# All four experts of the first mixture inside the attention block, mixed by diagonal products

## The chip, the cores and the metric

The kernel runs on one core of one Trainium2 chip. The metric is the device time of one execution in microseconds (us), the median of several runs.

## What is computed

3125 nodes with 256 features pass through four stages with residual sums: a graph network with three max-pooling layers, a mixture of four experts routed by a graph attention, a mean-pooling (SAGE) layer, and a mixture of sixteen experts. The change touches the second stage:

```
h = LN(x) @ W_gat                                   # [3125, 4 heads * 4 experts]
e = leaky_relu(a_src[src] + a_dst[dst], 0.2)        # 32768 edges + self loops, 4 heads
alpha = softmax of e over the edges into dst
scores = mean over heads of LN(segment_sum(h[src] * alpha) + b_gat)      # [3125, 4]
top2, w = softmax of the two largest scores
for ei in range(4):
    g = where(top2_index == ei, w, 0).sum(-1)
    out += g * (gelu(LN(x) @ W1[ei] + b1[ei]) @ W2[ei] + b2[ei])         # W1 256x512, W2 512x256, fp32
x = x + out
```

The experts' outputs don't depend on the scores; only the gates `g` do. A node uses two of the four.

## The kernel before

Nodes lie in 25 tiles of 128 partitions (`NT` = 25, the last one partly filled). `state` holds x, `pong` the normalised x, `ping` and `acc` are buffers of the same size [128, 25, 256]. The stages are blocks that follow each other, with a barrier of all engines between two of them.

`attention` first writes 25 tiles of projected rows to a DRAM table (`gat_table`, indirect DMAs of GpSimd, L2142), and gathers them back in another order (`own`, L2147). Then comes the edge loop: 19 turns of 4 quarters, 76 quarters in all. In each quarter SyncE fetches a slot list (L2127, L2128), GpSimd issues 4 indirect gathers of 128 rows (`att_rows`, L2156), VectorE computes the running maximum (L2209 to L2219), ScalarE one exponential (L2170), and VectorE adds the weighted rows to the tile's running sums (L2221 to L2234). GpSimd may be up to four quarters ahead (`s_used`). TensorE does nothing. Each wait in this loop is a `hold`: a wait and a count on a second semaphore. Behind the loop the sums are scattered and read back in node order (L2161, L2131), and VectorE makes the scores.

`route` (r0) finds the two best experts, the gates, and for every node and choice its place in a list sorted by expert. `run_experts` (e0) scatters `pong` twice to `sorted_x` in DRAM by these places (50 indirect DMAs, L2439), and works through it in units of 256 rows that belong to one expert: 4 transposes (L2485), 8 products up (L2494), 4 Gelu activations of 128x256 (L2528), 8 products down (L2504), 2 sums with the bias (L2548), store. A table load of ScalarE (`ACT_TABLE_LOAD`) stands ahead of an activation whose function may not be in the loaded table. `combine` (c0) gathers the two results of each node (50 indirect DMAs, L2598), adds them with their gates to `state` (L2650), normalises it into `ping` (L1896 to L1927), scatters `ping` to the table of the next layer (25 indirect DMAs, L2591) and clears `acc`. The SAGE layer begins with L1273. The second mixture uses the same three functions (r1, e1, c1) and isn't changed.

## Time and profile before

| | us |
|---|---|
| median of 3 runs | 3528.98 (3525.94 to 3530.23) |
| profiled execution, its own time | 3517.7 |
| its span | 3515.6 |
| edge loop of `attention`, 76 quarters | 1853 to 2231 |
| route r0 | 2277.5 to 2295.3 |
| run_experts e0 | 2295.3 to 2562 |
| combine c0, until SAGE begins | 2562 to 2671.5 |

The page of the profile, its parts 1 and 2:

```profile
PE 1829.5 (52%) x14394; PEld 1570.2 (45%) x14402; DVE 1738.7 (49%) x4728; ACT 668.1 (19%) x1230; POOL 1860.1 (53%) x1988
## 2 busy tenths in 40 slices
PE   2262002499869885878510000009914997359950
...
DVE  7368554476657876998503444301134665201125
ACT  0130000386620001010100111004322111013320
POOL 0467766477757765655157777550065772320036
PEclk9595555799989997999655555559957998579985
```

Each digit is the busy share of 88 us in tenths; PEclk is the granted clock of TensorE (9 is full speed, 2.4 GHz; 5 is half of it, 1.2 GHz). Columns 21 to 26 are the attention: PE is at 0 or 1, GpSimd at 5 to 7, VectorE at 0 to 4. Column 27 is the routing and the scatter, 28 and 29 are the experts with PE at 9, and 30 is mostly the combine with PE at 1.

### The profile page before, as it was taken

What the parts mean: (1) busy time and instruction counts of PE and PEld (TensorE: products, weight loads), DVE (VectorE), ACT (ScalarE), POOL (GpSimd) and SP (SyncE); (2) the same over time, 40 slices, a digit from 0 to 9 for tenths busy, and PEclk for the clock granted to TensorE, in tenths of its full rate; (3) what the DMA queues carried; (4) which work ended last, traced back from release to release, by engine and by line L of the source; (5) the groups of instructions that cost most, each with busy time, mean ns of one, the idle gap of its engine ahead of it and who ended that gap; (6) DMA issues with size and microseconds to landing.
All of it is one profiled execution on the core that took longest, in us unless ns stands there. A gap on an engine that the chain in (4) does not pass through costs nothing. (4 is left out here: it accounts for less than half of the span.)

```text
span 3515.6 us, 49117 instructions
## 1 busy us (share of the span) xinstructions
PE 1829.5 (52%) x14394; PEld 1570.2 (45%) x14402; DVE 1738.7 (49%) x4728; ACT 668.1 (19%) x1230; POOL 1860.1 (53%) x1988
## 2 busy tenths in 40 slices
PE   2262002499869885878510000009914997359950
PEld 1262002387758774767410000008804886248840
DVE  7368554476657876998503444301134665201125
ACT  0130000386620001010100111004322111013320
POOL 0467766477757765655157777550065772320036
PEclk9595555799989997999655555559957998579985
DMA  0312002477665555444101111032235653134422
GB/s 8 104 36 33 7 6 63 138 219 202 189 183 164 159 155 152 145 126 130 37 8 11 10 10 10 8 108 85 85 94 180 177 173 87 66 130 132 133 78 81
DMA packets 314425, 344.75 MB, mean 98 GB/s; under 512 B 92214, under 2 KB 274282, under 8 KB 314244
## 3 DMA queue, kind: packets, MB, share of 16 engines
q1 hardware_dynamic: 220724, 177.83, 17.0%
q0 software_dynamic: 75840, 147.61, 16.1%
q10 hardware_dynamic: 17680, 17.04, 1.6%
q8 instruction: 96, 1.57, 0.2%
q14 instruction: 85, 0.70, 0.1%
HBM read 258.10 MB, written 84.19 MB: 97 GB/s over the span
## 5 line engine op out<-in xcount | busy, mean ns | idle before, releaser
L1570 PE MATMUL mix_got<-mix_parts,mix_onehot 128*128 128x256 bf16 x5625 | 676.5, 281 | 117.4 <-issue 32.1
L1367 POOL DMA_INDIRECT mix_rows<-table,residue x549 | 544.5, 992 | 254.6 <-DVE acc L1634 136.0
L1570 PEld LDWEIGHTS mix_got<-mix_parts,mix_onehot 128*128 128x128 bf16 x5625 | 564.3, 101 | 215.6 <-issue 75.3
L2156 POOL DMA_INDIRECT att_rows<-gat_table,att_slots x304 | 286.8, 943 | 97.7 <-issue 85.1
L190 POOL DMA_INDIRECT slot_table_f<-src_f,slot_i_f x256 | 277.5, 1084 | 115.4 <-issue 76.8
L2548 DVE TENSOR_TENSOR e_y<-e_down,e_b 128x256 f32<-128x256 f32 x122 | 51.8, 425 | 563.3 <-PE e_down L2504 527.0
L2322 PE MATMUL r_ahead<-r_work,after 128*128 128x100 f32 (+1 forms) x4 | 2.4, 716 | 525.2 <-DVEq L2359 525.2
L1618 DVE TENSOR_TENSOR acc<-mix_got,acc 128x1024 f32<-128x1024 f32 (+1 forms) x210 | 232.7, 1108 | 81.6 <-PE mix_got L1570 67.7
L1634 DVE TENSOR_TENSOR acc<-acc,mix_rows 128x256 f32<-128x256 f32 x549 | 229.2, 423 | 76.3 <-DMA mix_rows<-table,residue 47.4
L2595 POOL MEMSET c_zero_row<- 1x256 f32 x2 | 0.6, 301 | 492.5 <-POOLq L84 492.5
L2494 PE MATMUL e_up<-e_turned,e_w 128*128 128x256 f32 x976 | 228.8, 389 | 16.3 <-issue 13.2
L2322 PEld LDWEIGHTS r_ahead<-r_work,after 128*128 128x128 f32 x4 | 1.0, 310 | 525.4 <-DVEq L2359 525.4
L1367 POOL DMA_INDIRECT sage_rows<-table,residue x183 | 185.4, 1013 | 69.2 <-issue 39.7
L2504 PE MATMUL e_down<-e_w,e_hidden 128*128 128x256 f32 x976 | 220.8, 379 | 0.0
L1562 PE MATMUL sage_got<-sage_parts,sage_onehot 128*128 128x256 bf16 x1875 | 218.9, 276 | 2.4 <-DVE sage_parts L1600 2.4
L2494 PEld LDWEIGHTS e_up<-e_turned,e_w 128*128 128x128 f32 x976 | 190.2, 196 | 46.0 <-issue 18.9
L1562 PEld LDWEIGHTS sage_got<-sage_parts,sage_onehot 128*128 128x128 bf16 x1875 | 186.0, 99 | 30.9 <-DVE sage_parts L1600 2.7
L2504 PEld LDWEIGHTS e_down<-e_w,e_hidden 128*128 128x128 f32 x976 | 180.7, 190 | 22.0
L1519 PE MATMUL mix_product<-mix_w,mix_turned 128*128 128x256 f32 x600 | 167.7, 429 | 39.8 <-ACT mix_turned L1439 29.0
L1622 DVE SCALAR_TENSOR_TENSOR acc<-mix_got,no_source,acc 128x256 f32<-128x256 f32 x375 | 156.4, 478 | 21.7 <-PE mix_got L1570 11.3
L2528 ACT ACTIVATE e_hidden<-e_up,e_b 128x256 f32<-128x256 f32 x244 | 113.6, 475 | 237.4 <-PE e_up L2494 236.2
L1519 PEld LDWEIGHTS mix_product<-mix_w,mix_turned 128*128 128x128 f32 x600 | 123.2, 216 | 67.1 <-ACT mix_turned L1439 37.4
(502 smaller groups left out, 3243.3 us busy)
## 6 DMA issues: line engine op xcount, KB each, us to landing
mix_onehot<-kept SPq DMA_DIRECT2D x350, 128.0 KB, 2.7
kept<-mix_onehot SPq DMA_DIRECT2D x175, 128.0 KB
sage_onehot<-kept SPq DMA_DIRECT2D x175, 128.0 KB, 2.6
e_rows<-sorted_x ACTq DMA_DIRECT2D x65, 256.0 KB, 2.7
e_w<-in_L_ffn_w_dram SPq DMA_DIRECT2D x32, 512.0 KB, 4.3
sorted_x<-e_y SPq DMA_DIRECT2D x61, 256.0 KB
mix_source<-chosen SPq DMA_DIRECT2D x90, 128.0 KB, 4.2
sorted_x<-zeros SPq DMA_DIRECT2D x8, 1408.0 KB
```

What stands on the lines that cost most here:

```text
L190: pool.indirect_dma_start(self.slot_table.rearrange("p (n o) -> (p n) o", o=1), bass.IndirectOffsetOnAxis(ap=self.slot_i[:, t:t + 1], axis=0),
L1367: pool.indirect_dma_start(rows[:, i % RING, :], None, table[:, :], bass.IndirectOffsetOnAxis(ap=slots[:, at:at + 1], axis=0)).then_inc(s_r ...
L1519: last = nc.tensor.matmul(product[:, i % 2, :], turned[:, q % 2, e * P:(e + 1) * P], w_sb[:, e, :], start=(e == 0), stop=(e == KC - 1))
L1562: last = nc.tensor.matmul(got[:, b, j, :], onehot[:, u % UNITS, j * P:(j + 1) * P], parts[:, part, t, :], start=False, stop=False, skip_gr ...
L1570: last = nc.tensor.matmul(got[:, b, j, :], onehot[:, u % UNITS, j * P:(j + 1) * P], parts[:, part, t, :], start=(m == 0 and part == 0), st ...
L1618: dve.tensor_tensor(mine, got[:, n % BANKS, 0:width, :], mine, op).then_inc(s_max, 1)
L1622: last = dve.scalar_tensor_tensor(out=acc[:, t, :], in0=got[:, n % BANKS, j, :], scalar=empty[:, g, t:t + 1], in1=acc[:, t, :], op0=ALU.ad ...
L1634: dve.tensor_tensor(acc[:, t, :], acc[:, t, :], rows[:, i % RING, :], op).then_inc(s_acc, 1)
L2156: pool.indirect_dma_start(rows[:, r, :], None, gat_table[:, :], bass.IndirectOffsetOnAxis(ap=slots[:, quarter, s:s + 1], axis=0)).then_inc ...
L2494: t = nc.tensor.matmul(up[:, m, 0:UNIT], w1_sb[:, b, c, m * P:(m + 1) * P], turned[:, c, :], start=(c == 0), stop=(c == 1))
L2504: t = nc.tensor.matmul(down[:, h, 0:C], hidden[:, m, h * P:(h + 1) * P], w2_sb[:, b, m, :], start=(m == 0), stop=(m == M - 1))
L2528: act.activation(hidden[:, m, :], up[:, m, 0:UNIT], func, bias=b1_sb[:, b, m:m + 1]).then_inc(s_hid, 1)
```

## The change

The products of the experts are moved into the attention block. There TensorE computes all four experts for all nodes, in pairs of tiles: a job is one pair and one expert (52 jobs, 100 halves of 128 rows). ScalarE's exponentials are now interleaved with the Gelu activations, VectorE's quarters with the additions of the bias (`evacuate`). How many of them come behind which quarter is fixed in the code by `evacuated` and `activated`: 18 halves (and the activations of 10 jobs) ahead of the loop, the other 82 in the next 62 quarters, one or two per quarter. The first 18 turns are written out in full, with plain waits in place of `hold`; the last turn stays a loop. All weights are loaded at the start of the block, behind a store of `state` to DRAM (`saved`), because the result of the fourth expert takes its buffer. `dense_gates` replaces `route` and gives a gate for each of the four experts (zero for two of them). `mix_experts` replaces `combine`: ScalarE multiplies the identity by each gate (100 diagonal matrices), TensorE sums the four experts' tiles through them (100 products), VectorE adds `state` read back from `saved`. `run_experts` isn't called for this mixture any more: its scatter, its store and the gather are gone. GpSimd, not VectorE, clears `acc`. The sorting of the edges is changed in one constant, which makes the number of turns at least 19, the number it has with this input.

The diff, without `dense_gates` (the first 14 and the gate instructions of `route`, two multiplications and a sum, all [128, 25, 4] or smaller) and the declarations:

```diff
+WOVEN = 18
+EARLY, LATE = 0.18, 62
...
-                chain.link(dve.tensor_scalar(L.ends[:, NT:NT + 1], L.ends[:, NT - 1:NT], unit - 1.0, float(L.per_turn), ALU.add, ALU.max))
+                chain.link(dve.tensor_scalar(L.ends[:, NT:NT + 1], L.ends[:, NT - 1:NT], unit - 1.0, float(L.per_turn if L.halves else L.per_turn * (WOVEN + 1)), ALU.add, ALU.max))
...
+    E, M = EXPERTS0, w1.shape[2] // P
+    jobs = [(v, e) for v in range((NT + 1) // 2) for e in range(E)]
+    pairs = [min(2, NT - 2 * v) for v in range((NT + 1) // 2)]
+    halves = [(u, h) for u, (v, e) in enumerate(jobs) for h in range(pairs[v])]
+    half_no = {uh: k for k, uh in enumerate(halves)}
+    hidden_work = [(u, m) for u in range(len(jobs)) for m in range(M)]
+
+    def evacuated(quarter):
+
+        return min(len(halves), int(len(halves) * (EARLY + (1.0 - EARLY) * (quarter + 1) / LATE)))
+
+    def activated(quarter):
+
+        return min(len(hidden_work), M * (halves[evacuated(quarter) - 1][0] + 2))
...
+            sp.dma_start(saved.rearrange("(t p) c -> p t c", p=P), ys[E - 1][:, :, :]).then_inc(s_saved, 16)
+            for e in range(E):
+                sp.dma_start(w1_sb[:, e, :, :], w1[e, :, :].rearrange("(k p) n -> p k n", p=P)).then_inc(s_weights, 16)
+                sp.dma_start(w2_sb[:, e, :, :], w2[e, :, :].rearrange("(k p) n -> p k n", p=P)).then_inc(s_weights, 16)
+                sp.dma_start(b1_sb[:, e, :], b1[e, :, :]).then_inc(s_weights, 16)
+                sp.dma_start(b2_sb[:, e, :], b2[e:e + 1, :].to_broadcast([P, C])).then_inc(s_weights, 16)
...
+            n = sp.value_load(turns[0:1, 0:1], min_val=WOVEN + 1, max_val=most_turns)
...
+            sp.wait_ge(s_weights, 64 * E)
...
+            def turn_over(v):
+                if v > 0:
+                    pe.wait_ge(s_turn, v)
+                for h in range(pairs[v]):
+                last.then_inc(s_flip, 1)
+
+            def rise(u):
+                v, e = jobs[u]
+                if e == 0:
+                    pe.wait_ge(s_turn, v + 1)
+                for m in range(M):
+                    if u > 0:
+                        pe.wait_ge(s_hid, M * (u - 1) + m + 1)
+                    for c in range(2):
+                        last = nc.tensor.matmul(up[:, m, 0:pairs[v] * P], w1_sb[:, e, c, m * P:(m + 1) * P],
+                                                turned[:, v % 2, c, 0:pairs[v] * P], start=(c == 0), stop=(c == 1))
+                    last.then_inc(s_up, 1)
+
+            def fall(u):
+                v, e = jobs[u]
+                for h in range(pairs[v]):
+                    k = half_no[(u, h)]
+                    if k >= 3:
+                        pe.wait_ge(s_y, k - 2)
+                    for m in range(M):
+                        if h == 0:
+                            pe.wait_ge(s_hid, M * u + m + 1)
+                        last = nc.tensor.matmul(down[:, k % 3, 0:C], hidden[:, u % 2, m, h * P:(h + 1) * P], w2_sb[:, e, m, :],
+                                                start=(m == 0), stop=(m == M - 1))
+                    last.then_inc(s_down, 1)
+
+            turn_over(0)
+            pe.wait_ge(s_weights, 64 * E)
+            rise(0)
+            for u, (v, e) in enumerate(jobs):
+                if e == 1 and v + 1 < len(pairs):
+                    turn_over(v + 1)
+                if u + 1 < len(jobs):
+                    rise(u + 1)
+                fall(u)
...
+            def copy_turned(v):
+                act.wait_ge(s_flip, v + 1)
+                act.activation(turned[:, v % 2, :, 0:pairs[v] * P], flipped[:, :, 0:pairs[v] * P], ACT.Copy).then_inc(s_turn, 1)
+
+            def activate(u, m):
+                v, e = jobs[u]
+                if m == 0 and e == 2 and v + 1 < len(pairs):
+                    copy_turned(v + 1)
+                act.wait_ge(s_up, M * u + m + 1)
+                if u >= 2:
+                    act.wait_ge(s_down, half_no[(u - 2, pairs[jobs[u - 2][0]] - 1)] + 1)
+                act.activation(hidden[:, u % 2, m, 0:pairs[v] * P], up[:, m, 0:pairs[v] * P], ACT.Gelu, bias=b1_sb[:, e, m:m + 1]
+                               ).then_inc(s_hid, 1)
...
+            act.wait_ge(s_weights, 64 * E)
+            copy_turned(0)
+            done = 0
+            while done < activated(-1):
+                activate(*hidden_work[done])
+                done += 1
+            for quarter in range(WOVEN * QUARTERS):
+                act.wait_ge(s_exp_go, quarter + 1)
+                act.activation(p[:, :, :], below[:, :, :], ACT.Exp).then_inc(s_exp, 1)
+                while done < activated(quarter):
+                    activate(*hidden_work[done])
+                    done += 1
+            with act.Fori(0, act.snap(n - WOVEN, min_val=1, max_val=most_turns)) as q:
                 for b in range(QUARTERS):
-                    hold(act, s_exp_go, QUARTERS * q + b + 1, s_pa)
+                    hold(act, s_exp_go, QUARTERS * q + WOVEN * QUARTERS + b + 1, s_pa)
...
+            def evacuate(k):
+                u, h = halves[k]
+                v, e = jobs[u]
+                dve.wait_ge(s_down, k + 1)
+                if e == E - 1 and v + h == 0:
+                    dve.wait_ge(s_saved, 16)
+                dve.tensor_tensor(ys[e][:, 2 * v + h, :], down[:, k % 3, 0:C], b2_sb[:, e, :], ALU.add).then_inc(s_y, 1)
+
+            dve.wait_ge(s_weights, 64 * E)
+            done = 0
+            while done < evacuated(-1):
+                evacuate(done)
+                done += 1
...
+            def at_once(sem, value):
+                dve.wait_ge(sem, value)
+
...
+            n = dve.value_load(turns[0:1, 0:1], min_val=WOVEN + 1, max_val=most_turns)
+            for q in range(WOVEN):
                 for quarter in range(QUARTERS):
-                    hold(dve, s_slots[quarter], 32 * q + 32, s_pv)
-                    t = dve.value_load(tiles[0:1, quarter:quarter + 1], min_val=0, max_val=NT)
-
...
+                    take(q, quarter, at_once)
+                    while done < evacuated(QUARTERS * q + quarter):
+                        evacuate(done)
+                        done += 1
+                chain.restart()
+            dve.wait_ge(s_y, len(halves))
+            with dve.Fori(0, dve.snap(n - WOVEN, min_val=1, max_val=most_turns)) as rest:
+                for quarter in range(QUARTERS):
+                    take(rest + WOVEN, quarter, held)
                 chain.restart()
             link(dve.tensor_scalar(total[:, :, :], total[:, :, :], 1e-16, None, ALU.add))
             link(dve.reciprocal(inv[:, :, :], total[:, :, :]))
@@ -2260,6 +2398,173 @@
             link(dve.tensor_tensor(natural[:, :, :], natural[:, :, :], over(att[:, 4, :], HE), ALU.add))
...
+def mix_experts(nc, const, name, ys, dense, saved, x, out, perm, acc, table):
+
+    E = EXPERTS0
+    groups = [(t, min(GROUP, NT - t)) for t in range(0, NT, GROUP)]
+    with ExitStack() as ctx:
...
+        def _(sp):
+            for t0, n in groups:
+                sp.dma_start(given[:, t0:t0 + n, :], saved[t0 * P:(t0 + n) * P, :].rearrange("(t p) c -> p t c", p=P)).then_inc(s_given, 16)
+            sp.wait_ge(s_zero, 1)
+            sp.dma_start(table[PAD_ROW:PAD_ROW + 1, :], zero_row[:, :]).then_inc(s_pad, 16)
+            sp.wait_ge(s_pad, 16)
...
+        @block.gpsimd
+        def _(pool):
+            pool.memset(zero_row[:, :], 0.0).then_inc(s_zero, 1)
+            for t0, n in groups:
+                pool.wait_ge(s_out, t0 + n)
+                for t in range(t0, t0 + n):
+                    pool.indirect_dma_start(table[:, :], bass.IndirectOffsetOnAxis(ap=perm[:, t:t + 1], axis=0),
+                                            out[:, t, :], None).then_inc(s_table, 16)
+                for t in range(t0, t0 + n):
+                    pool.memset(acc[:, t, :], 0.0).then_inc(s_cleared, 1)
+            pool.wait_ge(s_cleared, NT)
+            pool.wait_ge(s_table, 16 * NT)
...
+            for i, (t0, n) in enumerate(groups):
+                if i >= 2:
+                    pe.wait_ge(s_sum, i - 1)
+                for u in range(n):
+                    pe.wait_ge(s_diag, t0 + u + 1)
+                    for e in range(E):
+                        last = nc.tensor.matmul(mixed[:, i % 2, u, :], diag[:, i % 2, u, e, :], ys[e][:, t0 + u, :],
+                                                start=(e == 0), stop=(e == E - 1))
+                    last.then_inc(s_mix, 1)
...
+        def _(act):
+            def spread(i):
+                t0, n = groups[i]
+                if i >= 2:
+                    act.wait_ge(s_mix, t0 - GROUP)
+                for u in range(n):
+                    for e in range(E):
+                        last = act.activation(diag[:, i % 2, u, e, :], const["ident"][:, :], ACT.Copy, scale=dense[:, t0 + u, e:e + 1])
+                    last.then_inc(s_diag, 1)
...
+            def apply(i):
+                t0, n = groups[i]
+                act.wait_ge(s_apply, i + 1)
+                for u in range(n):
+                    act.activation(out[:, t0 + u, :], x[:, t0 + u, :], ACT.Identity, bias=shift[:, i % 2, u:u + 1],
+                                   scale=inverse[:, i % 2, u:u + 1]).then_inc(s_out, 1)
+
+            spread(0)
+            spread(1)
+            for i in range(len(groups)):
+                finish(i)
+                if i + 2 < len(groups):
+                    spread(i + 2)
+                apply(i)
+
+        @block.vector
+        def _(dve):
+            chain = Chain(dve, s_ch)
+            link, mark = chain.link, chain.mark
+            for i, (t0, n) in enumerate(groups):
+                tiles = slice(t0, t0 + n)
+                dve.wait_ge(s_mix, t0 + n)
+                if i == 0:
+                    dve.wait_ge(s_given, 16 * len(groups))
+                link(dve.tensor_tensor(x[:, tiles, :], mixed[:, i % 2, 0:n, :], given[:, tiles, :], ALU.add))
+                dve.sem_inc(s_sum, 1)
+                for u in range(n):
+                    mark(dve.bn_stats(stats[:, i % 2, u, :], x[:, t0 + u, :]))
+                chain.wait()
+                for u in range(n):
+                    mark(dve.bn_aggr(mean_var[:, i % 2, u, :], stats[:, i % 2, u, :]))
+                chain.wait()
+                dve.sem_inc(s_go, 1)
+                dve.wait_ge(s_sqrt, i + 1)
+                link(dve.reciprocal(inverse[:, i % 2, 0:n], inverse[:, i % 2, 0:n]))
+                link(dve.scalar_tensor_tensor(out=shift[:, i % 2, 0:n], in0=mean_var[:, i % 2, 0:n, 0], scalar=-1.0,
+                                              in1=inverse[:, i % 2, 0:n], op0=ALU.mult, op1=ALU.mult))
+                dve.sem_inc(s_apply, 1)
...
-        attention(nc, const, "att", narrow, f_att_src, f_att_dst, f_bgat, f_ln_g, f_ln_b, slot_table_f, block_tile_f,
-                  turns_f, perm_f, gat_table, agg, scores, edges_sent, list_b.T, perm, perm_ab)
-        route(nc, const, "r0", scores, EXPERTS0, place, store_at, gates, units)
-        run_experts(nc, const, "e0", EXPERTS0, f_w1, f_b1, f_w2, f_b2, ACT.Gelu, pong, store_at, sorted_x, cleared, units)
-        combine(nc, const, "c0", sorted_x, place, gates, pong, state, ping, perm, acc, tables[3])
+        with ExitStack() as held:
+            ys = [ping, acc, held.enter_context(nc.sbuf_tensor("third_y", [P, NT, C], F32)), state]
+            attention(nc, const, "att", narrow, f_att_src, f_att_dst, f_bgat, f_ln_g, f_ln_b, slot_table_f, block_tile_f,
+                      turns_f, perm_f, gat_table, agg, scores, edges_sent, list_b.T, perm, perm_ab, pong, f_w1, f_b1, f_w2, f_b2, ys, saved)
+            dense_gates(nc, const, "r0", scores, dense)
+            mix_experts(nc, const, "c0", ys, dense, saved, state, ping, perm, acc, tables[3])
```

## Rows read from the trace of the kernel before

**Rows 1.** Windows: us; busy PE, PEld, DVE, ACT, POOL; PEclk, DMA share, GB/s

```profile
1853.00:2231.00 378.00, 0.00 (x0) 0.00 (x0) 159.85 (x1064) 42.16 (x96) 281.89 (x299) 0.50 0.11 10
2277.00:2295.00 18.00, 1.17 (x4) 0.93 (x4) 13.77 (x73) 1.51 (x2) 0.16 (x1) 0.50 0.00 0
2295.00:2365.00 70.00, 1.09 (x4) 0.72 (x4) 0.00 (x0) 0.00 (x0) 47.99 (x50) 0.50 0.38 131
2365.00:2562.00 197.00, 192.99 (x936) 169.39 (x936) 22.10 (x52) 77.38 (x142) 0.00 (x0) 0.99 0.26 83
2562.00:2671.00 109.00, 0.00 (x0) 0.00 (x0) 40.34 (x115) 21.53 (x37) 74.04 (x76) 0.51 0.29 90
```

**Rows 2.** Timeline ahead of the loop: start, us, engine, line, [idle before <-releaser]

```profile
1771.43 0.33 SPq L2119 DMA_DIRECT2D gat_table<-att_blank  x1
1842.48 0.27 DVE L2189 TENSOR_TENSOR att_inv<-att_own 128x104 f32<-128x104 f32 x1 [65.37 <-DMA att_own<-gat_table,perm_f]
```

**Rows 3.** The windows view of PE alone: us, busy, PEclk, DMA share, GB/s

```profile
160.00:175.00 15.00, 10.15 (x275) 0.88 1.00 314
1560.00:1570.00 10.00, 5.79 (x50) 1.00 0.55 153
1735.00:1768.00 33.00, 31.67 (x150) 0.50 0.00 0
```

**Rows 4.** The waits of the edge loop: total us, times, longest us

```profile
DVE att_e L2209 <- DMA att_rows<-gat_table,att_slots: 119.7, 58, 9.4
POOL att_rows L2156 <- issue: 84.4, 277, 0.3
```

**Rows 5.** Timeline of the edge loop: first instructions of two quarters, one table load

```profile
1903.51 0.17 DVE L2209 TENSOR_TENSOR att_e<-att_rows,att_own 128x16 f32<-128x16 f32 x1 [1.43 <-DMA att_rows<-gat_table,att_slots]
1907.76 0.17 DVE L2209 TENSOR_TENSOR att_e<-att_rows,att_own 128x16 f32<-128x16 f32 x1 [1.47 <-DMA att_rows<-gat_table,att_slots]
...
2054.87 1.28 ACT L2170 ACT_TABLE_LOAD   x1 [4.63 <-DVEq L2218]
2056.53 0.23 DVE L2221 TENSOR_TENSOR att_ph<-att_rows,att_p 128x64 f32<-128x64 f32 x1 [1.50 <-ACT att_p L2170]
```

**Rows 6.** Timeline of products and activations, in the third pooling layer and the experts

```profile
1329.03 3.39 PE L1519 MATMUL mix_product<-mix_w,mix_turned 128*128 128x256 f32 x8 [0.69 <-ACT mix_turned L1439]
...
2377.60 1.79 ACT L2528 ACTIVATE e_hidden<-e_up,e_b 128x256 f32<-128x256 f32 x4
...
2544.12 3.62 PE L2494 MATMUL e_up<-e_turned,e_w 128*128 128x256 f32 x16
...
2550.05 0.42 DVE L2548 TENSOR_TENSOR e_y<-e_down,e_b 128x256 f32<-128x256 f32 x1 [5.19 <-PE e_down L2504]
2551.47 3.62 PE L2494 MATMUL e_up<-e_turned,e_w 128*128 128x256 f32 x16
```

**Rows 7.** Timeline: first instruction of the routing and of the block behind it

```profile
2277.51 0.26 DVE L2338 TENSOR_REDUCE r_best<-scores 128x25 f32<-128x100 f32 x1 [1.15 <-PEq L84]
2295.26 0.27 SPq L2469 DMA_DIRECT2D e_primed<-in_L_ffn_b_dram  x1
```

**Rows 8.** Lines and timeline: nearest pieces for the mixing, and the mixture's end

```profile
L1618 DVE TENSOR_TENSOR acc<-mix_got,acc 128x1024 f32<-128x1024 f32 x180 | 220.0, 1222 | 63.8 <-PE mix_got L1570 52.8 <-DVE ping L1687 2.5 <-DVE mix_mean_var L1659 2.5
...
L1354 POOL MEMSET acc<- 128x256 f32 x50 | 13.5, 329 | 0.0
...
L1896 DVE BATCH_NORM_STATS2 c_stats<-state 128x6 f32 (+1 forms) x25 | 8.9, 414 | 0.2
...
1746.63 1.66 ACT L2034 ACTIVATE gat_turned<-gat_flipped 128x256 f32<-128x256 f32 x4 [3.35 <-PE gat_flipped L2004]
...
2583.88 2.07 ACT L1927 ACTIVATE ping<-state,c_shift,c_inverse  x4 [0.81 <-DVEq L1920]
...
2661.97 0.96 POOL L2591 DMA_INDIRECT table<-ping,perm  x1 [0.30 <-issue]
2671.49 0.89 SPq L1273 DMA_DIRECT2D sage_here<-table  x2
```

172 lines of the change are left out of this document (132 added, 40 removed).

## Prediction

> **What bounds the kernel now.** I first cut the second stage into its parts with the windows view [rows 1]. The edge loop takes 378 us with TensorE at 0 and its granted clock at 0.50; the reader should see that GpSimd is busy 282 of them and VectorE 160. Behind it stand 18 us of routing, 70 us that are only a scatter by GpSimd, 197 us in which TensorE is busy 193 at a clock of 0.99, and 109 us of gathering and adding. These four run one after another, 394 us from the first instruction of the routing to the first of the next layer [rows 7, 8]. Who bounds the loop is in its waits [rows 4]: GpSimd never idles for more than 0.3 us at once, always for its own issue, while VectorE waits 119.7 us in 58 quarters for gathered rows. So GpSimd sets the pace, 378 / 76 = 5.0 us a quarter, and VectorE's own chain is shorter: where it has fallen behind, a quarter takes it 1907.76 - 1903.51 = 4.25 us [rows 5]. That leaves 0.75 us of cover for anything added to VectorE. ScalarE's exponential is inside that chain.
>
> **What goes.** The 394 us from route to SAGE, whole. Before is 3517.7 us in the profiled execution, which is 11.3 us (0.3%) under the median shown; I add these 11 us at the end.
>
> **Ahead of the loop.** The new chain is: store `saved` and load the weights, then 10 jobs, then VectorE goes on. From the code: 3.3 MB of `state`, 4 x 1.05 MB of weights and 0.5 MB of broadcast biases, 8.0 MB. Whole tiles moved at 314 GB/s with the DMA engines full [rows 3] and at 131 GB/s where nothing pressed them [rows 1]. I take 300, since nothing else loads the queues here: 27 us and 2 for landing, from 1771 [rows 2] to 1800. The bounds are 26 and 61 us. Then TensorE: a unit of 16 products and 4 transposes takes 2551.47 - 2544.12 = 7.35 us [rows 6]; the change transposes once for four jobs, so I take 7.0 us a job. VectorE's 18 halves need 10 jobs up and 9 down, 9.5 x 7.0 = 66.5, plus 3.4 for the cold start (4 such products took 3.39 us at the low clock [rows 6], half of that at the high one) and 0.6 for the last addition: 1870.5. VectorE began here at 1842.5, having waited 65 us for gathers [rows 2], which now hide the first part. So **+28 us**, from +20 (no cold start, jobs at 6.5) to +62 (slow weights). GpSimd's two series of gathers run under it and are not touched; its loop gathers wait for VectorE.
>
> The Trainium skill ("DMA: Bandwidth & Descriptors", "Anatomy of one DMA — SWDGE (gpsimd) path") fits a DMA as 2.0 us plus its bytes at 436 GB/s; an estimate by that page has the weights there after 20 us, 9 us earlier. The fastest row here shows 314 GB/s, and I go by the row.
>
> **In the loop, 62 quarters with added work.** On VectorE, per quarter: its chain of 4.25 us, less the counts of six `hold`s and the register arithmetic of their loop values. No row shows these alone; they lie in the gap of 1.47 us ahead of L2209 [rows 5], so the gain is between 0 and 1.0; I take 0.4, a gap of about 13 small instructions losing a third: 3.85. Then 82 additions of 128x256, 0.42 us each [rows 6], 0.45 with issue: 37 us in all. Then the table. Gelu and Exp alternate on ScalarE. The load stands behind the wait for VectorE's maximum: it started when L2218 released it, and L2221 then waited 1.50 us where it otherwise waits 0.23 [rows 5]. Listing `activated` gives 42 quarters with a Gelu behind the exponential, so 42 times a load of 1.28 before the next exponential lies on VectorE's chain: 54 us (the load to Gelu is beside it). Sum: 62 x 3.85 + 37 + 54 = 330 us. TensorE needs 42 x 7.0 = 294, GpSimd 62 x 5.0 = 310, ScalarE 42 x (2.56 + 1.79) [rows 5, 6] + 14 = 197. The three chains meet once in three quarters: where two jobs come in successive quarters, the second quarter's addition waits for products that began one Gelu behind the last exponential (1.28 + 0.45 + 3.45 + 1.73 + 0.2 = 7.1 us behind it; VectorE is there after about 6.7). 20 such meetings at 0.4 add 8: 338 us, 5.45 a quarter. The bounds are 310 (GpSimd) and 62 x 6.3 = 390 (each quarter waits for such a meeting). TensorE is busy 294 of 338, 87%; 58% busy with wide products kept it at clock 1.00 in the window from 1560 [rows 3], so I price it at the high clock.
>
> The last 14 quarters have no additions, and GpSimd is four quarters ahead by then: 10 x 3.85 + 4 x 4.25 + 1.28 = 57 us, where GpSimd's ten remaining quarters are 50. I take 57. The loop is 395 instead of 378: **+17 us**, from -11 to +69. `dense_gates` keeps about 20 small linked instructions of the 18 us [rows 1, 7] and none of the chain over 25 tiles: **7 us** (5 to 10).
>
> **The mixing.** `given`, 3.3 MB at 300 GB/s, is there after 14 us; VectorE's first group then needs 1.22 for the sum and 4 x 0.41 for statistics [rows 8] and some 0.5 for the rest: 17.4. The root with its table load: 19. From there ScalarE bounds a group of four tiles: 16 diagonals, 4 normalisations (2.07 [rows 8]), a root and waits (0.6). No row shows a 128x128 copy with a scale; 256 columns without one take 1.66 / 4 = 0.42, with two operands 2.07 / 4 = 0.52 [rows 8], so half the columns lie between 0.25 and 0.45; 0.35 is the middle. A group is 5.6 + 2.07 + 0.6 = 8.3 us; TensorE's 16 products are 6.9, GpSimd's four scatters and four clears 4 x 1.26 + 4 x 0.33 = 6.4 [rows 8]. Four full groups, then 6.5 for the two that have little or no spreading left: 19 + 33 + 6.5 = 58.7; GpSimd's last full group 6.4; from the last scatter's issue to SAGE 9.5, as in 2661.97 to 2671.49 [rows 8]. Together **75 us** (62 with short diagonals and a quick `given`, 105 with TensorE at the low clock).
>
> **Sum.** -394 + 28 + 17 + 7 + 75 = -267. 3517.7 - 267 = 3250.7, and with the 11 us 3262.
>
> **The rivals.**
> (a) The evacuation waits for products in each job's quarter, not once in three quarters. For it: each job passes ScalarE, TensorE and VectorE in one fixed order, and an exponential can't overtake a Gelu. Against it: the code is a job ahead. Price: half of a job's down products, 1.7 us, in 42 quarters, +71: 3333.
> (b) The weights come at 131 GB/s: +34: 3296.
> (c) Exp and Gelu share a table: nothing is switched, and the loop falls to GpSimd's 310: -28: 3234. The trace doesn't refute it; it shows loads before Exp and before Gelu, but at the start of loop bodies.
> (d) A switch costs VectorE twice: ScalarE is still busy with the load to Gelu and the Gelus when the next maximum is ready, or has to empty first. A second 1.28 us in 42 quarters is 54: 3316. Against it: L2221 waited only 1.27 us longer with a load [rows 5], and from one exponential to the next there are 4 us for a load and four Gelus of 3.1. That load followed an idle ScalarE, though. The Trainium skill ("ScalarE: Activation LUTs", "What ACT_TABLE_LOAD costs") puts 1380 ns of drain beside each load; an estimate by it is 42 x 1.38 = 58 us. Its section "Table sets: the hidden batching unit" has Exp and Gelu in different sets, which speaks against (c).
> (e) Slower than before: TensorE stays at 1.2 GHz. In the projection ahead of the attention it was busy 31.7 of 33 us and the clock stayed at 0.50 [rows 3], so being busy is not enough; its products were 16 columns wide. At 0.85 a product [rows 6] a job is 13.8 us. Ahead of the loop +62; the loop is then TensorE's, 42 x 13.8 = 580 for 338, +242; the mixing +30. Together +334: 3596. It decides the sign once TensorE does four fifths of its added work at the low clock (267 / 334). Against it: the experts' products have the same shape and had 0.99 [rows 1].
>
> **How the numbers follow.** My forecast has 0.60, its own range 3235 to 3290; (a) 0.16, (b) 0.08, (c) 0.04, (d) 0.05, (e) 0.03; 0.04 is left for a cost that I don't see. The range from 3232 to 3350 takes in the forecast, (a), (b), (c) and (d), less their tails, together 0.8. About 0.2% is what a measurement of this kernel can tell from no change. Faster 0.96, same 0.01, slower 0.03.
>
> **What would show it.** In the profile after: VectorE's first instruction behind the gathers (`att_inv`) at about 1870; the first product up at about 1800; 42 table loads to Exp; quarters of 5.4 us in the first 62 and 4.1 behind; TensorE over 80% busy with clock 1.00 from about 1890; 75 us from the end of the gates to SAGE, ScalarE the busiest. Wrong would be: VectorE waiting for TensorE on `att_down` by more than 30 us in the loop (a), a clock under 0.9 there (e), no table loads (c), or a mixing that waits for `given` or for TensorE all through.

## The result and the profile after

| | before | after |
|---|---|---|
| median, us | 3527.46 (3521.30 to 3530.23, 4 runs) | 3229.12 (3224.10 to 3234.01, 4 runs) |
| profiled execution, its span | 3515.6 | 3222.4 |

The ratio is 0.9156, 95% interval 0.9137 to 0.9176: 298 us less. The prediction said 3262 us, with a range from 3232 to 3350, so the time lies 3 us below the range. Cut at the same instructions, the two profiled executions differ like this:

| stretch | before | after | difference | predicted |
|---|---|---|---|---|
| until the attention block starts | 1769.15 | 1771.65 | +2.5 | 0 |
| block start to `att_inv`, ahead of the loop | 73.3 | 101.4 | +28.1 | +28 |
| `att_inv` to the end of the edge loop | 390.0 | 390.4 | +0.4 | +17 |
| from there to the gates | 45.0 | 45.7 | +0.7 | 0 |
| gates | 17.75 | 6.5 | -11.25 | -11 |
| experts and combine, now the mixing | 376.2 | 67.0 | -309.3 | -301 |
| SAGE to the end | 844.1 | 839.7 | -4.4 | 0 |
| sum | 3515.6 | 3222.4 | -293.2 | -267 |

These are the same cuts in the profile after. The windows view (us; busy PE, PEld, DVE, ACT, POOL; PEclk, DMA share, GB/s) answers to [rows 1], stage by stage:

```profile
1771.00:1803.00 32.00, 1.08 (x4) 0.71 (x4) 2.77 (x5) 0.52 (x1) 17.81 (x22) 0.50 0.79 258
1803.00:1873.00 70.00, 69.78 (x317) 61.05 (x318) 7.51 (x18) 22.81 (x45) 30.14 (x32) 0.96 0.05 7
1884.00:2194.00 310.00, 287.19 (x1330) 246.66 (x1330) 165.40 (x949) 190.41 (x324) 234.41 (x249) 0.98 0.13 11
2194.00:2262.00 68.00, 0.00 (x0) 0.00 (x0) 29.56 (x197) 4.31 (x15) 47.30 (x51) 0.53 0.13 10
2309.00:2316.00 7.00, 0.00 (x0) 0.00 (x0) 4.88 (x20) 1.75 (x3) 0.26 (x1) 0.50 0.00 1
2316.00:2383.00 67.00, 45.46 (x200) 39.11 (x200) 21.46 (x71) 44.37 (x133) 30.88 (x51) 0.83 0.29 98
```

First come 32 us of transfers, with the DMA engines 79% busy. Then 70 us in which TensorE never stops. In the loop's first 62 quarters TensorE is busy 287 of 310 us at a clock of 0.98, and still the loop is as long as before. The timeline has the cuts themselves: the end of the transfers and `att_inv` (answering to [rows 2]), the first and last instruction of the gates (to [rows 7]), the mixing's first sum, its last scatter and the start of SAGE (to [rows 8]):

```profile
1803.22 9.01 PE L2217 MATMUL att_up<-att_turned,att_w 128*128 128x256 f32 x28 [30.43 <-ACT att_turned L2248]
1873.06 0.26 DVE L2309 TENSOR_TENSOR att_inv<-att_own 128x104 f32<-128x104 f32 x1
...
2309.24 0.26 DVE L2439 TENSOR_REDUCE r_best<-scores 128x25 f32<-128x100 f32 x1 [1.35 <-PEq L86]
2315.74 0.30 POOL L2491 MEMSET c_zero_row<- 1x256 f32 x1 [20.04 <-POOLq L86]
2328.17 1.23 DVE L2554 TENSOR_TENSOR state<-c_mixed,c_given 128x1024 f32<-128x1024 f32 x1 [13.29 <-DMA c_given<-saved]
2377.16 0.97 POOL L2495 DMA_INDIRECT table<-ping,perm  x1 [0.17 <-issue]
2382.70 0.88 SPq L1275 DMA_DIRECT2D sage_here<-table  x2
```

The end of the loop is the one multiplication of `att_mixed` by `att_inv`, found in the tile view of `att_mixed` before and after:

```profile
L2239 DVE TENSOR_TENSOR att_mixed<-att_mixed,att_inv x1: 592/592/592, 2232.5 to 2232.5; 128x416 f32<-128x416 f32 x1
```

```profile
L2377 DVE TENSOR_TENSOR att_mixed<-att_mixed,att_inv x1: 593/593/593, 2263.5 to 2263.5; 128x416 f32<-128x416 f32 x1
```

2232.5 - 1842.5 and 2263.5 - 1873.1 are 390.0 and 390.4 us. The experiments are measured by this pair below.

The waits of the 314 us from 1880 (total us, times, longest us) answer to [rows 4]:

```profile
DVE att_e L2328 <- DMA att_rows<-gat_table,att_slots: 79.0, 51, 9.6
POOL att_rows L2190 <- issue: 71.0, 233, 0.3
...
DVE third_y L2299 <- PE att_down L2230: 8.6, 5, 3.5
...
DVE att_ph L2340 <- ACT att_p L2269: 2.1, 5, 0.8
```

GpSimd still waits only for its own issue, and VectorE still waits 79 us for gathered rows. Not all of that is cover that is left: 9.6 us are the loop's first wait, and each of the other 50 holds a gap of some 0.54 us that stands there without a wait too (run one), so about 42 us are left. It waits for products 28 us in 24 times (8.6, 7.5, 6.9 and 5.0 us ahead of the additions into the four results), and for the exponential 2.1 us in all, although 42 loads of the Exp table lie in this stretch. The last line is where the prediction failed first. The timeline of ScalarE shows why:

```profile
2000.06 1.28 ACT L2257 ACT_TABLE_LOAD   x1
2001.35 1.57 ACT L2257 ACTIVATE att_hidden<-att_up,att_b 128x256 f32<-128x256 f32 x4
2002.94 1.28 ACT L2269 ACT_TABLE_LOAD   x1
2005.50 0.22 ACT L2269 ACTIVATE att_p<-att_below 128x20 f32<-128x20 f32 x1 [1.28 <-DVEq L2337]
```

The load for the next exponential starts at 2002.94, as soon as the Gelus end; only then does ScalarE wait for VectorE's maximum, 1.28 us. In the loop body of the kernel before, the load came behind that wait [rows 5]. Whether the loop body or the activation ahead decides the place, no run tells apart.

### The profile page after: what moved, and what is told of

It is laid out like the page before. It is cut to its first block and busy times, and to the rows that moved or that the text cites. A ratio compares the mean times of both kernels' runs of the same rounds, so it can differ in the third digit from the quotient of the medians.

```text
span 3222.4 us, 48879 instructions
## 1 busy us (share of the span) xinstructions
PE 2047.0 (64%) x15339; PEld 1753.6 (54%) x15340; DVE 1734.1 (54%) x4679; ACT 789.1 (24%) x1472; POOL 1767.7 (55%) x1912
## 5 line engine op out<-in xcount | busy, mean ns | idle before, releaser
L2217 PE MATMUL att_up<-att_turned,att_w 128*128 128x256 f32 (+1 forms) x832 | 191.0, 384 | 55.7 <-ACT att_turned L2248 30.4
L2217 PEld LDWEIGHTS att_up<-att_turned,att_w 128*128 128x128 f32 x832 | 156.7, 197 | 84.2 <-DMA att_b<-in_L_ffn_b_dram 30.8
L2853 DVE TENSOR_TENSOR e_y<-e_down,e_b 128x256 f32<-128x256 f32 x70 | 29.7, 425 | 318.4 <-PE e_down L2809 271.7
L1521 PE MATMUL mix_product<-mix_w,mix_turned 128*128 128x256 f32 x600 | 168.3, 430 | 40.9 <-ACT mix_turned L1441 28.1
L2230 PE MATMUL att_down<-att_w,att_hidden 128*128 128x256 f32 x800 | 181.2, 379 | 1.2 <-ACT att_hidden L2257 1.2
L2230 PEld LDWEIGHTS att_down<-att_w,att_hidden 128*128 128x128 f32 x800 | 151.6, 190 | 22.0 <-DVE third_y L2299 1.6
L2799 PE MATMUL e_up<-e_turned,e_w 128*128 128x256 f32 x560 | 132.5, 392 | 13.1 <-issue 11.6
L2799 PEld LDWEIGHTS e_up<-e_turned,e_w 128*128 128x128 f32 x560 | 109.8, 197 | 31.1 <-issue 15.4
L2809 PE MATMUL e_down<-e_w,e_hidden 128*128 128x256 f32 x560 | 126.7, 379 | 0.0
```

What stands on the lines that cost most here:

```text
L1521: last = nc.tensor.matmul(product[:, i % 2, :], turned[:, q % 2, e * P:(e + 1) * P], w_sb[:, e, :], start=(e == 0), stop=(e == KC - 1))
L2217: last = nc.tensor.matmul(up[:, m, 0:pairs[v] * P], w1_sb[:, e, c, m * P:(m + 1) * P], turned[:, v % 2, c, 0:pairs[v] * P], start=(c == 0) ...
L2230: last = nc.tensor.matmul(down[:, k % 3, 0:C], hidden[:, u % 2, m, h * P:(h + 1) * P], w2_sb[:, e, m, :], start=(m == 0), stop=(m == M - 1))
L2799: t = nc.tensor.matmul(up[:, m, 0:UNIT], w1_sb[:, b, c, m * P:(m + 1) * P], turned[:, c, :], start=(c == 0), stop=(c == 1))
```

## The experiments

All but the last start from the changed kernel, whose median is 3229.1; where a kernel was timed, its ratio is to the kernel before. "The loop" is the pair of rows above. The kernel before was timed again beside each group of runs, and its median there lay between 3523.2 and 3527.5 us, so a difference of a few us between two medians below says little by itself; where it matters, the profile's rows decide.

**One: the load of the Exp table behind the wait again.** A Gelu of one element between the wait and the exponential keeps the Gelu table in use:

```diff
                 act.wait_ge(s_exp_go, quarter + 1)
+                if quarter == 0 or activated(quarter - 1) > activated(quarter - 2):
+                    act.activation(speck[:, :], const["eps"][:, 0:1], ACT.Gelu)
                 act.activation(p[:, :, :], below[:, :, :], ACT.Exp).then_inc(s_exp, 1)
```

> A Gelu of one element, written between ScalarE's wait for VectorE's maximum and the exponential in the 43 quarters that follow a Gelu, so that the Gelu table is still in use when the wait ends and the load of the Exp table must lie behind it, on VectorE's chain, where the prediction had it. Theory A, the place of the load alone was wrong and VectorE's own chain is the predicted 3.85 us a quarter: 62 x 3.85 + 37 + 43 x 1.5 + 8 = 348 us against GpSimd's 310, so about +27 us. Theory B, the chain is only about 3.25 us without its holds: 62 x 3.25 + 37 + 43 x 1.5 = 303 us, still under GpSimd's 310, so 0 to +5 us, with VectorE's waits for the exponential grown from 2 to about 60 us and its waits for gathered rows shrunk by as much.

Measured: 3228.5 us, ratio 0.9165 (0.9150 to 0.9180), the loop 390.5. VectorE's waits in the same 314 us:

```profile
DVE att_ph L2343 <- ACT att_p L2272: 60.9, 41, 1.5
DVE att_e L2331 <- issue: 29.3, 54, 1.0
DVE att_e L2331 <- DMA att_rows<-gat_table,att_slots: 14.3, 8, 9.4
```

The load is on VectorE's chain now, 41 times 1.49 us, and the waits for rows fall from 79 to 14 us: nearly all cover is used up, and the time stays. So the loads alone would not have cost what I predicted; VectorE's own work had to be shorter too (theory B). Its length can be read where VectorE neither waits for rows nor for a load. The first two rows enclose a quarter with one addition, the last two a quarter behind the 62nd, with none:

```profile
1986.88 0.17 DVE L2331 TENSOR_TENSOR att_e<-att_rows,att_own 128x16 f32<-128x16 f32 x1 [1.01 <-issue]
...
1990.57 0.18 DVE L2331 TENSOR_TENSOR att_e<-att_rows,att_own 128x16 f32<-128x16 f32 x1 [0.54 <-issue]
...
2217.41 0.18 DVE L2331 TENSOR_TENSOR att_e<-att_rows,att_own 128x16 f32<-128x16 f32 x1 [1.08 <-issue]
2221.07 0.17 DVE L2331 TENSOR_TENSOR att_e<-att_rows,att_own 128x16 f32<-128x16 f32 x1 [1.08 <-issue]
```

That is 3.69 us with an addition and 3.66 without, where the prediction had 3.85 and 0.45 more for the addition. The addition is 0.42 us long and costs 0.03: with it, the gap ahead of the next quarter is 0.54 us instead of 1.08. So theory B was right in its sum and not in its terms: the chain is not 3.25 with the additions beside it, it is 3.66 with the additions almost free. The 62 quarters took 316.4 us (1884.66 to 2201.08, first instruction to first instruction), of which VectorE waited 62.5 for exponentials and 14.2 for products. That leaves 240 us for its own work, and the prediction had 276 (62 x 3.85 + 37). In the changed kernel these quarters took 311.0; the 5 us more came back in the last 14 quarters, where VectorE needs 3.66 us and GpSimd 5.0.

**Two: that, and the counting waits back.** `take(q, quarter, at_once)` becomes `take(q, quarter, held)` in the written-out turns.

> As the run before, and the 72 written-out quarters take the counting waits (wait and count) that the loop body has. Both theories: VectorE's chain goes back to the 4.25 us that the edge loop of the kernel before shows, 62 x 4.25 + 37 + 43 x 1.5 + 8 = 372 us against GpSimd's 310, and the remaining 14 quarters take 60 instead of 70: about +50 us. If the counts cost nothing, it stays where the run before is; each 0.1 us that they cost is worth 6 us here.

Measured: 3254.4 us, ratio 0.9239 (0.9224 to 0.9255), 26 above the run before; the loop 418.9 (1874.5 to 2293.4). A quarter with one addition and no wait, and one behind the 62nd with none:

```profile
1993.13 0.17 DVE L2331 TENSOR_TENSOR att_e<-att_rows,att_own 128x16 f32<-128x16 f32 x1 [1.01 <-issue]
...
1997.28 0.18 DVE L2331 TENSOR_TENSOR att_e<-att_rows,att_own 128x16 f32<-128x16 f32 x1 [0.90 <-issue]
...
2243.85 0.18 DVE L2331 TENSOR_TENSOR att_e<-att_rows,att_own 128x16 f32<-128x16 f32 x1 [1.43 <-issue]
2247.97 0.18 DVE L2331 TENSOR_TENSOR att_e<-att_rows,att_own 128x16 f32<-128x16 f32 x1 [1.43 <-issue]
```

4.15 and 4.12 us: the counts are worth 0.46 us a quarter, with an addition or without. The loop body of the kernel before needs 4.25 [rows 5], only 0.13 more, and it holds a short wait for the exponential in each quarter that the written-out ones don't show:

```profile
1905.24 0.23 DVE L2221 TENSOR_TENSOR att_ph<-att_rows,att_p 128x64 f32<-128x64 f32 x1 [0.23 <-ACT att_p L2170]
```

That only 28 of the expected 50 us came is mostly due to the additions. I had 300 us for VectorE's own work in the 62 quarters (62 x 4.25 + 37). They took 344.5 us (1885.23 to 2229.71), of which 67.2 were waits for exponentials and 15.5 for products, so the work was 262. Against run one, the loop is 28.4 us longer, all of 62 x 0.46 = 28.5: with the load behind the wait, VectorE's chain was already as long as GpSimd's.

**Three: the additions twice.**

```diff
                 dve.wait_ge(s_down, k + 1)
+                if k >= evacuated(-1):
+                    link(dve.tensor_tensor(spare[:, :], down[:, k % 3, 0:C], b2_sb[:, e, :], ALU.add))
```

> Every one of the 82 additions inside the edge loop is made twice, the first time into a spare tile that nobody reads: about 45 us more of VectorE's work. If VectorE's chain bounds the loop or is near it (the prediction's 338 us of 310), +40 to +60 us. If GpSimd bounds it with room (theory B: 62 x 3.25 + 37 + 45 = 284 us of 310), within 3 us of the changed kernel, and VectorE's waits for gathered rows shrink from 79 us by about 40.

Measured: 3233.6 us, ratio 0.9177 (0.9161 to 0.9192). The loop is 390.5 again; the block began 9 us later in the profiled execution, so the 4.5 us of the median aren't the loop's. The waits for rows shrank as expected:

```profile
DVE att_e L2331 <- DMA att_rows<-gat_table,att_slots: 43.5, 33, 9.6
```

Without the 9.6 us of the loop's first wait and 0.54 us of gap in each of the other 32, VectorE had some 17 us of room left even so. A second addition that is waited for is not free as the first is: a quarter with one pair took 4.13 to 4.26 us.

**Four: fewer halves ahead of the loop.** `EARLY, LATE = 0.10, 70`.

> EARLY and LATE go from 0.18 and 62 to 0.10 and 70: 10 halves instead of 18 ahead of the loop, 90 instead of 82 spread over 70 quarters instead of 62. If what the change costs ahead of the loop is the ten jobs that VectorE waits for, and the loop stays GpSimd's, VectorE's first instruction behind the gathers moves from 101.4 us after the block's start to about 73 (the gathers of own rows end there), and the loop keeps its 389 us: -25 to -28 us. TensorE then has 1.29 halves, 4.5 us, for each quarter of 5.0. If the loop is near the bound of another engine, a part of it comes back in the loop.

Measured: 3199.7 us, ratio 0.9085 (0.9070 to 0.9100), 29 below the changed kernel; `att_inv` is at 1844.92, 73.6 us behind the block's start, and the loop takes 390.5. The whole cost ahead of the loop is gone, since VectorE now waits for its gathers and no longer for products:

```profile
1844.92 0.27 DVE L2309 TENSOR_TENSOR att_inv<-att_own 128x104 f32<-128x104 f32 x1 [1.53 <-DMA att_own<-gat_table,perm_f]
```

**Five: the same work packed into 45 quarters.** `EARLY, LATE = 0.18, 45`.

> LATE goes from 62 to 45: the 82 halves inside the loop are spread over 45 quarters, 1.82 halves or 0.91 job a quarter. If TensorE's 7.0 us a job is right, it needs 6.4 us for a quarter in which GpSimd needs 5.0: 45 x 6.4 = 287 us, then 27 quarters at GpSimd's 5.0 and four already gathered at 3.3, 435 us against 380: +50 us, with TensorE busy over 95% of the first 285 us of the loop and VectorE waiting for its products in nearly every quarter. If the products had room (jobs of 5.5 us), it would cost nothing.

Measured once: 3283.0 us; the loop 443.4 (1879.6 to 2323.0), +53. The windows view of its 285 us from 1880, and the first four groups of VectorE's waits from 1885 to 2165:

```profile
1880.00:2165.00 285.00, 276.54 (x1306) 243.10 (x1304) 127.22 (x698) 178.70 (x292) 176.19 (x187) 0.99 0.10 9
```

```profile
DVE acc L2299 <- PE att_down L2230: 26.0, 12, 3.2
DVE third_y L2299 <- PE att_down L2230: 25.3, 14, 2.8
DVE att_e L2328 <- issue: 23.3, 42, 0.9
DVE ping L2299 <- PE att_down L2230: 23.2, 12, 2.8
```

TensorE is busy 97%, and this is what the prediction's rival (a) looks like: about 96 us of waits for products in 50 times (with `state`'s 21.4). The spread decides: 0.66 job a quarter hides behind GpSimd's 5.0 us, 0.91 does not.

**Six: `given` in parts.** One semaphore for each of the seven loads, and each group waits for its own:

```diff
-                if i == 0:
-                    dve.wait_ge(s_given, 16 * len(groups))
+                dve.wait_ge(s_part[i], 16)
```

> In the mixing each of the seven loads of `given` gets a semaphore of its own, and a group waits for its own load alone. The first sum started 12.4 us after the block's first product, having waited 13.3 us for all of `given`. Theory A: only the fill waits for it, then each group is bounded by ScalarE and TensorE (6.8 us): the first sum comes when its own products are done, 5 to 6 us earlier, and all later ones shift with it: -5 us. Theory B: the wait covered the fill of the other chains (32 diagonals, the load of the root's table, products at the low clock), and nothing or 1 us is gained.

Measured: 3228.1 us, ratio 0.9165 (0.9150 to 0.9180), about 1 us below the changed kernel. In the profile the first sum comes 10.2 us behind GpSimd's first clear of the block, where it was 12.4. The wait for `given` only gave way to one for TensorE:

```profile
2327.09 1.23 DVE L2554 TENSOR_TENSOR state<-c_mixed,c_given 128x1024 f32<-128x1024 f32 x1 [11.06 <-PE c_mixed L2511]
```

That is nearer to theory B: a wait of 13.3 us, and right behind it another of 11. TensorE needs 6.9 us for the group's 16 products, 1.35 from the clear to the first of them, which waits for a diagonal, and 1.8 more for a cold start. It had been idle for 123 us, and the first tile's four products took 3.57 us in the changed kernel (2317.09 to 2320.66, at a granted 0.50), the second tile's 1.77 (until 2322.43). These rows of that kernel show the first of the four of each tile, a product being two records:

```profile
2317.09 1.22 PE L2510 MATMUL c_mixed<-ping,c_diag 128*128 128x256 f32 x2 [123.42 <-ACT c_diag L2522]
...
2320.66 0.64 PE L2510 MATMUL c_mixed<-ping,c_diag 128*128 128x256 f32 x2
```

**Seven: that, and the clears on VectorE.**

```diff
-                for t in range(t0, t0 + n):
-                    pool.memset(acc[:, t, :], 0.0).then_inc(s_cleared, 1)
...
                 dve.sem_inc(s_apply, 1)
+                mark(dve.memset(acc[:, tiles, :], 0.0))
```

> As the run before, and the seven clears of `acc` move from GpSimd, behind its scatters, to VectorE, behind each group's shift. GpSimd's share of a group falls from 6.0 to 5.0 us. Before, GpSimd bounded the last three groups (6.0 us from scatter to scatter); now ScalarE and TensorE do up to the last: another -2 to -3 us beside the run before. It is no gain if memory traffic of the clears holds GpSimd's scatters up or if VectorE becomes late with the root's input.

Measured: 3224.8 us, ratio 0.9155 (0.9139 to 0.9170). From GpSimd's first clear of the block to its first of SAGE it is 63.1 us; it was 66.3 in the run before and 68.1 in the changed kernel. The clears gave the 3 us that were expected. The median moved by 4 us from the changed kernel's, which is within its spread.

**Eight: the weights first.** They are loaded ahead of the store of `saved`, and each expert's have a semaphore of their own, which TensorE, ScalarE and VectorE wait for at the expert's first job.

> The weights are loaded ahead of the store of `saved`, and each expert's have a semaphore of their own. If TensorE's start is what the transfers of 8 MB set (1803.2, 31.5 us after the block's start, at 258 GB/s), the first product starts some 7 us after the block's start, and VectorE's first instruction behind the gathers moves by the same 24 us, from 101.4 to 77 us after the block's start, as the gathers of own rows end at 73: -22 to -24 us, the loop unchanged. If the ten jobs' start is held by something else or the first addition into `state` now waits for the store, less than 10.

Measured: 3207.0 us, ratio 0.9109 (0.9093 to 0.9125), 22 below the changed kernel. The block starts at 1767.3 in this profile. The first product comes 11.0 us behind that instead of 31.6, 20.6 us nearer (24.5 were expected), and 69.0 us ahead of `att_inv` (1847.2), as in the changed kernel (69.8). So `att_inv` comes 79.9 us behind the block's start, 21.5 less than 101.4, and the loop takes 390.5:

```profile
1778.23 9.01 PE L2219 MATMUL att_up<-att_turned,att_w 128*128 128x256 f32 x32 [9.83 <-DMA att_b<-in_L_ffn_b_dram]
```

**Nine: the four that gained, together.** Weights first, `EARLY, LATE = 0.10, 70`, `given` in parts, clears on VectorE.

> The four edits that gained, together: weights first with a semaphore for each expert, 10 halves ahead of the loop and 90 over 70 quarters, `given` in parts, clears on VectorE. Ten halves are done some 11 + 38 us after the block's start, ahead of the gathers of own rows, which end at 73 and then set the start of the loop alone: -28 us, not -22 - 29. The mixing gives -4 as in the run before. Together -32 us from the changed kernel, about 3197 us. More than that would say that something behind the loop gained as well, less that TensorE's 0.64 job a quarter no longer fits into GpSimd's 5.0 us.

Measured: 3198.2 us, ratio 0.9072 (0.9059 to 0.9085), 31 below the changed kernel: as expected, and the fastest kernel that gathers all edges, though it can't be told from run four (0.9070 to 0.9100). `att_inv` is 74.5 us behind the block's start, where run four had 73.6: the gathers of own rows set the start of the loop alone, so weights that come earlier add nothing to fewer halves.

**Ten: three gathers in place of four.**

```diff
-                    for s in range(SLOTS):
+                    for s in range(SLOTS - 1):
                         r = quarter * SLOTS + s
                         pool.indirect_dma_start(rows[:, r, :], None, gat_table[:, :],
```

> GpSimd gathers three rows a slot block in place of four and VectorE doesn't wait for the fourth, which is a zeroed row: a quarter of the edges is left out of the attention, so the scores are others; the work of TensorE, ScalarE and VectorE is the same. GpSimd then needs 3.75 us a quarter. It shows what lies just behind GpSimd in the loop. If TensorE's job of 7.0 us is next: 41 x 7.0 = 287 us for the quarters with work and 14 x 3.75 = 53 behind, 340 against 380: -38 us. If VectorE's own chain were next with the load and the meetings on it, as the prediction had it (338 us), the loop would stay at 390: less than -5 us. If nothing but GpSimd bounded it, -76 x 1.25 = -95 us.

Measured: 3191.1 us, ratio 0.9054 (0.9040 to 0.9068); the loop 351.3 (1874.3 to 2225.6), 39 less. It is TensorE's now:

```profile
1880.00:2166.00 286.00, 277.28 (x1321) 243.36 (x1320) 164.16 (x941) 186.11 (x317) 180.25 (x192) 0.99 0.11 10
```

Behind GpSimd's 310 us for the 62 quarters stands TensorE, with 41 jobs in 296 us (from `att_inv` to the last addition), 7.2 each.

**Eleven: three gathers, and the load behind the wait.**

> Three gathers as in the run before (a quarter of the edges left out), and the load of the Exp table held behind ScalarE's wait as in the first experiment. With GpSimd out of the way it shows what the load's place is worth. Theory B's chain for VectorE is 62 x 3.25 + 37 + 43 x 1.5 = 303 us, plus what it waits for products: 10 to 25 us longer than the run before, where 287 us of TensorE bound the loop. If the load costs VectorE nothing even then, the two runs agree within 3 us.

Measured once: the loop 379.5 (1870.8 to 2250.3), 28 us longer than in run ten, the last addition 322 us behind `att_inv` in place of 296. VectorE waits again for each load, and these waits now set the pace (1890 to 2166):

```profile
DVE att_ph L2344 <- ACT att_p L2272: 53.9, 36, 1.5
```

So the place of the load is worth nothing under four gathers and 28 us under three, by one execution of each. That is a little more than I expected; the chains of ScalarE, TensorE and VectorE meet, as the prediction's 8 us for meetings had it in small.

**Twelve: the written-out turns alone, on the kernel before.** VectorE's and ScalarE's first 18 turns are written out with plain waits, and nothing else is changed.

> The kernel before with one part of the change alone: the first 18 turns of the edge loop on VectorE and ScalarE are written out, with plain waits in place of the counting ones; no experts in it. The time is that of the kernel before within 3 us, since GpSimd sets the loop's pace. What it shows is VectorE's own chain while it makes up arrears, which the loop of the kernel before runs at 4.25 us a quarter with a gap of 1.47 us ahead of the first instruction: about 3.3 us with a gap of about 0.5 if what the changed kernel shows comes from the writing out, 3.85 with a gap of 1.07 if the prediction's 0.4 us was right.

Measured: 3524.8 us against 3526.9, ratio 0.9995 (0.9985 to 1.0005): no difference, as expected. VectorE waited for rows in all 63 quarters of the window, so its own chain shows nowhere alone. But the shortest quarter is 3.87 us with a gap of 1.30 (2168.99 to 2172.86), 0.21 and 0.22 more than run one's 3.66 and 1.08. So the chain is 3.66 here too, written out and without experts, with a gap of 1.08 and not the 0.5 that the changed kernel shows behind an addition. That answers the second question: the chain lies nearer to the 3.85 than to the 3.3.

```profile
DVE att_e L2211 <- DMA att_rows<-gat_table,att_slots: 149.8, 63, 3.4
```

## Why the prediction was right, and where it failed

**Ahead of the loop (+28), right.** The first product came at 1803.2, 1800.7 without the 2.5 us by which the whole block was late (forecast 1800), and the ten jobs took 69.8 us (forecast 66.5 + 3.4 + 0.6). The loads moved 258 GB/s and kept the DMA engines 79% busy; rival (b) was wrong. The faster transfer that the Trainium skill's fit gives ("DMA: Bandwidth & Descriptors", "Anatomy of one DMA — SWDGE (gpsimd) path", 436 GB/s) isn't borne out for these 8 MB. Run eight shows that the weights' place behind the store of `saved` costs 20.6 us of waiting, and run four that with fewer jobs ahead the whole cost is gone.

**In the loop (+17, measured +0.4): the step that failed.** The bound was right: GpSimd needs 310 us for the 62 quarters, and the loop can't fall under it. What failed is the 338 us that I laid beside it for VectorE. Two of its terms were wrong, and a third was a little high:

- "42 times a load of 1.28 before the next exponential lies on VectorE's chain: 54 us" is an order that the trace doesn't have. I had read it from a loop body, where the load came behind the wait [rows 5]. In the written-out turns it comes ahead of the wait, right behind the Gelus, in time that ScalarE has anyway: VectorE waited 2.1 us for exponentials, not 54.
- The 37 us for 82 additions at 0.45 took for granted that their length adds up with the chain's. Most of it lies in the gap ahead of the next quarter, which I had counted in the 3.85 as well: 3.69 us with an addition, 3.66 without.
- The 0.4 us for counting waits and loop arithmetic were nearly right. The gap went from 1.47 us to 1.08, as forecast, and the wait of 0.23 for the exponential went too: 4.25 less 3.66 is 0.6.

By run one VectorE's own work is 240 us, where I had 276. Without either mistake the sum stays under 310: 338 - 54 = 284 with the load in its place, or 338 - 36 = 302 with the work as measured. I had to be wrong in both to forecast a longer loop. Run one shows that with the work as it is, the load on VectorE's chain costs nothing in the end, and run two shows that 0.46 us more a quarter then costs 28. The 57 us for the last 14 quarters were no term of their own: GpSimd needed 69 (2194.65 to the end of the loop), and VectorE had no arrears.

**TensorE (87% busy forecast, 93% measured).** A job of 7.0 us is confirmed by runs five and ten. Rival (e) was wrong: the granted clock was 0.96 to 0.98 where the jobs ran and 0.83 in the mixing, and in the stage's other windows above, where TensorE was idle, 0.50 to 0.53. Rival (a) was wrong at this spread, 28 us of waits that GpSimd's pace covered, and right at that of run five. Rival (c), one table for both functions, was wrong by the 42 loads each way, though its 3234 came nearest to the time: what it would have done for the loop, the place of the loads did.

**The drain of rival (d).** ScalarE's rows show a load, the Gelus behind it and the next load back to back (2000.06 + 1.28, 2001.35 + 1.57, 2002.94), no second delay. The Trainium skill ("ScalarE: Activation LUTs", "What ACT_TABLE_LOAD costs") has a drain of 1380 ns beside each load; the 1283 ns of the load itself agree, the drain isn't seen here.

**The gates (7), right:** 6.5 us.

**The mixing (75, measured 67), a size.** The first root starts 15.7 us after the start (2331.45) instead of 19: `given` was there after 12.4, not 14, and the root's table was loaded ahead of the wait for VectorE (2325.23), as in the loop, where I had put it behind. From there to the last scatter I had 46 us, and it took 45.7, but by another way. ScalarE's group of four tiles is 6.83 us where I had 8.3, since a diagonal takes 0.29, not 0.35, and there are hardly any waits; that is 6 us in four groups. GpSimd gave them back: its last three groups follow each other at 6.0 us, scatters and clears, and end the block. From the last scatter to SAGE it is 5.5 us, where the combine had shown 9.5 [rows 8]; why was not looked into. ScalarE's rows:

```profile
2325.23 1.28 ACT L2528 ACT_TABLE_LOAD   x1
2331.45 0.30 ACT L2528 ACTIVATE c_inverse<-c_mean_var,eps 128x4 f32<-128x4 f32 x1 [4.94 <-DVEq L2562]
2331.66 4.76 ACT L2522 ACTIVATE c_diag<-ident,dense 128x128 f32<-128x128 f32 x16
2336.32 2.06 ACT L2534 ACTIVATE ping<-state,c_shift,c_inverse 128x256 f32<-128x256 f32 x4
```

**The rest.** The stretch from SAGE to the end is 4.4 us shorter, which no run looked into. And the profiled execution lies 5 us under its median where the one before lay 11 under; I had added the 11. 17 + 8 + 4 + 6, less the 2.5 ahead of the block, make up the 33 us between 3262 and 3229.

## What to carry to other kernels

Where one engine's issue sets a loop's pace, ask for each engine beside it how much room it has per turn, and spread added work by the scarcest: here TensorE had 0.37 us of 5.0 a quarter, and 62 quarters hid what 45 could not. Work that is put ahead of such a loop to ease it costs its full length as soon as it outlasts what the loop waits for anyway. An instruction that is put where an engine only issues can cost far less than its length, so its price is the distance between two rows with it and without it. And an order of instructions read from a loop body (here, where a table is loaded) needn't be that of the same lines written out in full.

## What the runs showed that I had not expected

- The load of a table sat behind the semaphore wait at the start of a loop body, and ahead of it in written-out code behind another activation. Held behind the wait by a one-element Gelu, it cost VectorE 1.49 us each time.
- A quarter of 14 small VectorE instructions takes 4.25 us in a loop with counting waits, 4.12 written out with them, 3.66 written out with plain ones.
- An addition of 0.42 us behind such a quarter adds 0.03 to it, and two add 0.1 when both products are there (run ten, with three gathers: 3.71 us with two, from 2041.16 to 2044.87, and 3.59 with none, from 2170.97 to 2174.56).
- A 128x128 copy with a scale for each partition starts every 0.29 us (16 in 4.76), a 128x256 one with scale and bias every 0.49 (four in 2.06). The Trainium skill ("ScalarE: Activation LUTs", "What ACT_TABLE_LOAD costs") gives 186 ns, 93 more for a pointer operand and 0.833 ns a column, with 93 ns of overlap from one to the next, 0.29 us; the rows agree, and the middle that I took between rows was above it.
- After 123 us of idling, TensorE's first four products took 3.57 us at the granted 0.50, and the next four 1.77: a cold start of 1.8 us that stood behind the wait for `given` and came to light when that was shortened.
